# Reading expert offsets one register at a time, and moving the shared expert and the mixes around a mixture-of-experts loop

## The chip, the core and the metric

The kernel runs on one core of a Trainium2 chip. A core has five engines that run on their own and meet only through semaphores: TensorE (matmuls into PSUM), VectorE, ScalarE, GpSimd (here for indirect DMAs and a few elementwise operations) and SyncE (queues DMAs). In the profile they are PE (PEld for its weight loads), DVE, ACT, POOL and SP. Each has a sequencer, which works through its program in order: it passes work to the engine and handles register instructions itself. In the profile these are marked with a q (PEldq, DVEq, POOLq, SPq). The metric is the device time of one execution in microseconds (us), the median of several runs.

## The reference

Two transformer layers on x of shape (2, 1024, 256), each followed by a layer norm. The last step is the one that matters here, the feed-forward part of the second layer: a mixture of 8 experts of which each token takes the best 2, plus a shared expert.

```
scores = jax.nn.softmax(jnp.einsum('th,eh->te', xf, gate_w), axis=-1)
topk_w, topk_i = jax.lax.top_k(scores, K)
topk_w = topk_w / jnp.sum(topk_w, axis=-1, keepdims=True)
cw = jnp.zeros_like(scores).at[jnp.arange(T)[:, None], topk_i].add(topk_w)
g = jnp.einsum('th,ehi->eti', xf, wg)
u = jnp.einsum('th,ehi->eti', xf, wu)
hgated = jax.nn.silu(g) * u
eo = jnp.einsum('eti,eih->eth', hgated, wd)
y = jnp.einsum('te,eth->th', cw, eo)
shared = jax.nn.silu(xf @ sg) * (xf @ su) @ sd
return (y + shared).reshape(b, s, h)
```

Here K is 2, a token has 256 channels, an expert's inner size is 128 and the shared expert's is 256. The result is added to x, and the sum is normalised over the 256 channels.

## The kernel before

The attention and the quantised layer take the first 560 us and aren't touched. The part that counts is `tail`, the feed-forward of the second layer. It handles two batches (b = 0, 1) of 1024 tokens, that is four chunks c of 512 tokens, each in 4 tiles t of 128.

**Routing.** TensorE computes the logits (line 510), VectorE softmax and the top 2 (`choose`), TensorE ranks of the tokens within their expert (`ranks`), VectorE the row of each token in a list sorted by expert (`positions`). The list of a batch has NJ = 23 tiles of 128 rows, each with tokens of one expert only. GpSimd sends the tokens there (`send`, 16 indirect DMAs, into `x_rows`). `starts_at[b]` holds, for each of the 23 tiles, the column at which its expert's weights begin.

**The expert loop.** n runs over 46 tiles (23 per batch). For a tile, TensorE turns the tokens (`turn`, line 2243), multiplies by gate and up weights (`gate_up`, 2261), turns the product (`turn_h`, 2269) and multiplies by the down weights (`down`, 2275). Iteration n has the order gate_up(n), down(n-2), turn(n+2), turn_h(n-1). ScalarE copies the turned tokens (2176), does silu (2183) and keeps the result (`keep`, 2189); VectorE multiplies (`product`, 2339) and copies the turned product (`keep_h`, 2344). SyncE loads tiles eight ahead (2119) and stores results into `e_rows` (2124). gate_up and down address their weights by a register, `offset[n]`. These registers are filled by `starts(b)` at line 2250, once for each batch: the first time behind shared_down(0), the second inside iteration n = 12.

**The shared expert.** `shared(n)` (2218, n = 0 to 7, two per chunk) and `shared_down(c)` (2231) run on TensorE, with silu on ScalarE (2171), a product on VectorE (2325) and `shared_sum(c)` (2333), which adds the result to x. Chunks 0 and 1 have `shared` ahead of the loop, but only shared_down(0) is there; shared_down(1) and chunks 2 and 3 follow the loop.

**Gathering back.** GpSimd's `fetch(b)` (2156) brings each token's two expert rows into `picked`, 16 indirect DMAs a batch. It waits until all stores of the batch have landed, and fetch(1) also until all 16 mixes of batch 0 are done, since both use `picked`. VectorE's `mix(b, q, k)` (2354) adds them with their shares, q = 0 to 3 for pairs of tiles, k for the first and second choice. Half of the fetch is enough for q = 0 and 1. Then `statistics` (2361), a norm's `scale` (line 323 and the short operations after it) and `finish` (2366) end a batch, and SyncE stores it.

The order on each engine is the order in which the Python functions are called in the engine's program; no scheduler moves anything. `NT2` is 46, `NC` is 4, `BEFORE` a constant.

Of the kernel before, what the change touches and what calls it, by code (L numbers as in the profile page):

```python
# [16 lines left out]
C = 256  # L17
T = 1024
NB = 2
# [4 lines left out]
NC = NT // CT  # L24
# [5 lines left out]
EXPERTS = 8  # L30
INNER = 128
SHARED = 2
NJ = (2 * T + EXPERTS * (P - 1)) // P
# [36 lines left out]
def build(nc, a, out):  # L70
    ctx = ExitStack()
    with ctx:
# [2010 lines left out]
        def tail(route, bank_free):  # L2083
# [18 lines left out]
                return (4, 5) if e == 0 else (2, 3)  # L2102

            def down_bank(c):
                return 4 if c == NC - 1 else 0

            def summed(b):

# [97 lines left out]
            @on("tensor")  # L2206
            def _(pe):
                def shared(n):
                    c, e = n // 2, n % 2
                    if n >= 2:  # L2210
                        pe.wait_ge(s_mul_s, n - 1)
                    if n == 4:
                        pe.wait_ge(s_e, BEFORE + NT2)
                    if n == 5:
                        pe.wait_ge(s_h, BEFORE + NT2)
                    for bank, w in zip(shared_banks(e), (sg, su)):
                        for kk in range(2):
                            last = nc.tensor.matmul(ps[:, bank, :], w[:, kk, e * P:(e + 1) * P],  # L2218
                                                    xTs[c // 2][:, kk, c % 2 * CH:(c % 2 + 1) * CH],
                                                    start=kk == 0, stop=kk == 1)  # L2220
                    last.then_inc(s_gu_s, 1)

                def shared_down(c):
                    pe.wait_ge(s_mul_s, 2 * c + 2)
                    if c == 1:
                        pe.wait_ge(s_hT, BEFORE + NT2)
                    if c == 2:
                        pe.wait_ge(s_sum_s, 2)
                    for t in range(CT):
                        for e in range(SHARED):  # L2230
                            last = nc.tensor.matmul(ps[:, down_bank(c) + t // 2, t % 2 * C:(t % 2 + 1) * C],
                                                    shared_h[:, c % 2, e, t * P:(t + 1) * P], sd[:, e, :],
                                                    start=e == 0, stop=e == SHARED - 1)
                    last.then_inc(s_down_s, 1)

                def turn(n):
                    pe.wait_ge(s_in[n % 8], 16 * (len(loads[LOADED[n % 8]]) + n // 8 + 1))
                    if n == 0:
                        pe.wait_ge(s_sum_s, 1)
                    else:  # L2240
                        pe.wait_ge(s_xT, BEFORE + n)
                    for kk in range(2):
                        last = nc.tensor.transpose(ps[:, 0, kk * P:(kk + 1) * P],
                                                   x_slot[:, n % 8, kk * P:(kk + 1) * P], ident[:, :])
                    last.then_inc(s_tx, 1)

                def starts(b):

                    pe.wait_ge(route.s_starts, b + 1)
                    _, values = nc.values_load_multi_w_load_instructions(  # L2250
                        starts_at[b][0:1, 0:NJ], engines=(mybir.EngineType.PE,), min_val=0, max_val=(EXPERTS - 1) * C,
                        skip_runtime_bounds_check_because="VectorE takes the minimum with the last expert's offset")
                    for j in range(NJ):
                        offset[b * NJ + j] = values[j]

                def gate_up(n):
                    if n == 0:
                        pe.wait_ge(s_mul_s, 4)
                    pe.wait_ge(s_xT, BEFORE + n + 1)
                    for kk in range(2):  # L2260
                        last = nc.tensor.matmul(ps[:, 2 + n % 2, 0:C], xT_slot[:, n % 2, kk, :],  # L2261
                                                wgu[:, kk, bass.ds(offset[n], C)], start=kk == 0, stop=kk == 1)
                    last.then_inc(s_gu, 1)

                def turn_h(n):
                    pe.wait_ge(s_h, BEFORE + n + 1)
                    if n >= 1:
                        pe.wait_ge(s_hT, BEFORE + n)
                    nc.tensor.transpose(ps[:, 1, 0:P], h_slot[:, n % 2, :], ident[:, :]).then_inc(s_th, 1)

                def down(n):
                    pe.wait_ge(s_hT, BEFORE + n + 1)
                    if n >= 2:
                        pe.wait_ge(s_e, BEFORE + n - 1)
                    nc.tensor.matmul(ps[:, 4 + n % 2, 0:C], hT_slot[:, n % 2, :], wd[:, bass.ds(offset[n], C)],  # L2275
                                     start=True, stop=True).then_inc(s_d, 1)

                pe.wait_ge(s_shared_w, 16 * len(expert_weights["shared"]))
                shared(0)
                shared(1)  # L2280
                route.project(pe, 3, 0)
                bank_free(pe)
                route.project(pe, 3, 1)
                shared_down(0)
                starts(0)
                shared(2)
                shared(3)
                for m in (2, 3):
                    for kk in range(2):
                        route.turn(pe, m, kk)  # L2290
                route.logits(pe, 1)
                turn(0)
                turn(1)
                pe.wait_ge(s_expert_w, 16 * len(expert_weights["experts"]))
                for n in range(NT2 + 2):
                    if n < NT2:
                        gate_up(n)
                    if n == 3:
                        route.ranks(pe, 1)
                    if n == 12:  # L2300
                        starts(1)
                    if n >= 2:
                        down(n - 2)
                    if n + 2 < NT2:
                        turn(n + 2)
                    if 1 <= n <= NT2:
                        turn_h(n - 1)
                shared(4)
                shared_down(1)
                shared(5)  # L2310
                shared(6)
                shared_down(2)
                shared(7)
                shared_down(3)

            @on("vector")
            def _(dve):
# [28 lines left out]
                def mix(b, q, k):  # L2346

                    dve.wait_ge(s_back[b][q // 2], 16 * TPB)
                    if k == 0:
                        dve.wait_ge(s_sum_s, 2 * b + q // 2 + 1)  # L2350
                    else:
                        dve.wait_ge(s_mixed, 2 * TPB * b + 4 * q + 2)
                    for t in (2 * q, 2 * q + 1):
                        vec.scalar_tensor_tensor(out=summed(b)[:, t, :], in0=picked[:, k, t, :],  # L2354
                                                 scalar=share[:, k, b * TPB + t:b * TPB + t + 1], in1=summed(b)[:, t, :],
                                                 op0=ALU.mult, op1=ALU.add).then_inc(s_mixed, 1)
# [28 lines left out]
                        route.keep_turned(dve, m, kk)  # L2385
                route.shift(dve, 1)
                route.choose(dve, 1)
                for n in range(NT2 + 1):
                    if n < NT2:
                        product(n)  # L2390
                    if n >= 1:
                        keep_h(n - 1)
                    if n == 3:
                        route.positions(dve, 1)
                    if 36 <= n < 40:
                        mix(0, (n - 36) // 2, n % 2)
                    if n in (40, 41):
                        statistics(0, n - 40, 0)
                shared(4)
                shared_sum(1)  # L2400
                for k in range(2):
                    mix(0, 2, k)
                shared(5)
                for k in range(2):
                    mix(0, 3, k)
                statistics(0, 2, 1)
                shared(6)
                early = Norm(dve, NB, s_end, None, 0, 2)
                early.k.then(statistics(0, 3, 1))
                shared_sum(2)  # L2410
                early.scale()
                finish(0, 0, 0)
                shared(7)
                finish(0, 1, 1).then_inc(s_o, 1)
                for q in (0, 1):
                    for k in range(2):
                        mix(1, q, k)
                statistics(1, 0, 0)
                late = Norm(dve, NB + 1, s_end, None, 0)
                late.k.then(statistics(1, 1, 0))  # L2420
# [163 lines left out]
```

## Time and profile before

| | us |
|---|---|
| median of 3 runs | 724.39 |
| the three runs | 722.25, 724.39, 726.4 |
| profiled execution, device time | 726.4 |
| its span | 724.7 |
| TensorE busy in the span | 648.7 (90%) |
| VectorE, ScalarE, GpSimd busy | 391.6, 406.0, 234.7 |

The profiled execution is the slowest of the three runs, and its span is 1.7 us shorter than its device time. All times within the trace count from the start of the span. Busy shares are means over stages with different limits: what the change is worth must be read in the last 150 us.

### The profile page before, as it was taken

The page shows a single profiled execution, that of the slowest core. Times are in us where ns is not written, and L with a number is a line of the kernel's source. Part 1 is how long each engine was busy: PE and PEld are TensorE (multiplying, and loading weights), DVE is VectorE, ACT ScalarE, POOL GpSimd, SP SyncE.
Part 4 walks back from the last instruction along what each step waited for, and adds up shares of the span by engine and source line. Part 5 has one row for each costly group of instructions (what it writes and reads, how often), then busy time and mean ns, then how long its engine had stood idle before and what let it go on. Part 6 is the DMA issues. An engine that isn't in the chain of part 4 may idle for free.

```text
span 724.7 us, 11105 instructions
## 1 busy us (share of the span) xinstructions
PE 648.7 (90%) x3703; PEld 304.4 (42%) x3703; DVE 391.6 (54%) x977; ACT 406.0 (56%) x609; POOL 234.7 (32%) x254
## 2 busy tenths in 40 slices
PE   4998889999998979999979999999999988999970
PEld 1555522222432344445422222252434567788540
DVE  1478615433477696969451333337565644335377
ACT  1235677888677832544448888858765034555100
POOL 0002532445323223213442334514125405244071
PEclk9998599999999989879898999999989989999995
DMA  8600143333125700000414554525471306576142
GB/s 272 167 0 14 43 75 54 57 56 52 35 37 146 236 2 0 0 16 1 73 34 80 89 87 77 86 41 82 78 218 52 123 9 210 176 205 211 37 143 89
DMA packets 54714, 62.69 MB, mean 87 GB/s; under 512 B 10710, under 2 KB 41427, under 8 KB 54499
## 3 DMA queue, kind: packets, MB, share of 16 engines
q1 hardware_dynamic: 51579, 53.50, 31.8%
q0 software_dynamic: 3072, 8.39, 3.8%
q8 instruction: 34, 0.56, 0.3%
q14 instruction: 29, 0.24, 0.1%
HBM read 28.79 MB, written 18.35 MB: 65 GB/s over the span
## 4 chain that ended last, share of the span: by engine, by line
PE 53%; DVE 16%; SPq 13%; ACT 6%; issue 6%; DMA 3%; POOL 2%; POOLq 0%; DVEq 0%; ACTq 0%
PE ps L1390 13%; PE ps L1373 10%; PE ps L2261 5%; SPq L1086 4%; ACT probs L1467 4%; SPq L1093 3%; PE ps L2218 3%; PE ps L1770 3%; PE ps L2275 3%; SPq L1061 2%; PE ps L456 2%; PE ps L712 2%; DVE raw L1274 1%; POOL parts_mem L2156 1%; PE ps L1757 1%
## 5 line engine op out<-in xcount | busy, mean ns | idle before, releaser
L1467 ACT ACTIVATE probs<-ps 128x1024 f32<-128x1024 f32 (+1 forms) x320 | 276.1, 961 | 77.9 <-PE ps L1373 77.4
L1373 PE MATMUL ps<-ops_mem 99*128 99x512 bf16 (+3 forms) x768 | 166.5, 338 | 14.3 <-issue 6.7
L1390 PE MATMUL ps<-probs,vstat 128*32 128x512 f32 (+3 forms) x1536 | 168.8, 512 | 7.8 <-DVE raw L1274 6.2
L1476 POOL TENSOR_SCALAR_AFFINE_SELECT probs<-probs 128x512 f32<-128x512 f32 x128 | 85.3, 666 | 220.6 <-ACT probs L1467 220.0
L1373 PEld LDWEIGHTS ps<-ops_mem 99*128 99x128 bf16 x768 | 58.5, 99 | 161.3 <-ACT probs L1467 85.5
L1274 DVE COPY raw<-ps 128x512 f32<-128x512 f32 x32 | 22.1, 690 | 145.7 <-PE ps L1390 145.6
L1390 PEld LDWEIGHTS ps<-probs,vstat 128*32 128x32 f32 x1536 | 31.4, 109 | 72.0 <-issue 49.9
L2156 POOL DMA_INDIRECT parts_mem<-e_rows,w1qkv x32 | 32.3, 1010 | 55.5 <-DVE yT L2354 27.5
L2261 PE MATMUL ps<-parts_mem,probs 128*128 x184 | 48.6, 388 | 0.0
L630 POOL DMA_INDIRECT x_rows<-xres,w1qkv x32 | 32.5, 1015 | 41.6 <-DVE w1qkv L614 32.6
L887 POOL TENSOR_TENSOR parts_mem<-parts_mem 128x512 bf16<-128x512 f32 x12 | 13.8, 1158 | 70.5 <-DVE probs L956 57.5
L1770 PE MATMUL ps<-ops_mem,w1qkv 128*128 128x512 f32 x64 | 36.4, 697 | 0.1
L1932 POOL TENSOR_TENSOR parts_mem<-probs,parts_mem 128x512 bf16<-128x512 f32 x16 | 18.5, 1166 | 50.6 <-ACT parts_mem L1898 50.6
L2261 PEld LDWEIGHTS ps<-parts_mem,probs 128*128 128x128 f32 x184 | 32.3, 196 | 2.6
L712 PE MATMUL ps<-yT,probs 128*128 128x512 f32 x48 | 26.5, 679 | 7.2 <-DMA yT<-in_xT 7.2
L816 ACT COPY ops_mem<-ps 128x512 f32<-128x512 f32 x12 | 7.0, 586 | 44.7 <-PE ps L736 44.7
L2275 PE MATMUL ps<-parts_mem,probs 128*128 x92 | 27.9, 384 | 4.0 <-DVE probs L2344 2.4
L2339 DVE TENSOR_TENSOR probs<-probs,ps 128x128 f32<-128x128 f32 x46 | 13.1, 286 | 32.8 <-ACT probs L2183 32.3
L2183 ACT ACTIVATE probs<-ps 128x128 f32<-128x128 f32 x46 | 12.8, 278 | 25.5 <-PE ps L2261 25.5
L2171 ACT ACTIVATE probs<-ps 128x512 f32<-128x512 f32 x8 | 4.8, 597 | 39.6 <-PE ps L2218 39.6
L1286 DVE TENSOR_TENSOR yT<-raw,den 128x512 f32<-128x512 f32 x32 | 26.0, 811 | 1.1
L1281 DVE STREAM_TRANSPOSE den<-raw 128x512 f32<-128x512 f32 x32 | 22.6, 708 | 3.6 <-DMA yT<-in_zeros 3.0
(212 smaller groups left out, 921.8 us busy)
## 6 DMA issues: line engine op xcount, KB each, us to landing
ops_mem<-parts_mem SPq DMA_DIRECT2D x276, 64.0 KB
x_rows<-in_blank SPq DMA_DIRECT2D x2, 2944.0 KB, 16.4
vres<-x_rows SPq DMA_DIRECT2D x46, 128.0 KB, 2.3
e_rows<-probs SPq DMA_DIRECT2D x46, 128.0 KB, 2.1
ops_mem<-parts_mem SPq DMA_DIRECT2D x66, 32.0 KB
yT<-in_xT SPq DMA_DIRECT2D x4, 512.0 KB, 7.9
xres<-in_x SPq DMA_DIRECT2D x1, 2048.0 KB, 14.7
rope<-in_rope SPq DMA_DIRECT2D x1, 1024.0 KB
```

The lines of the kernel that those rows point to most:

```text
L630: nc.gpsimd.indirect_dma_start(out=x_rows[b], out_offset=bass.IndirectOffsetOnAxis(ap=slots[b][:, k * TPB + t:k * TPB + t + 1], axis=0), i ...
L712: last = nc.tensor.matmul(ps[:, A + AT[m, n] % 2, :], w0qkv[:, kk, n * P:(n + 1) * P], xT0[:, kk, m * CH:(m + 1) * CH], start=kk == 0, sto ...
L1086: sp.dma_start(qT[n * HD:n * HD + HD, buf, j::2, :], tq[32 * g + HD * j:32 * g + HD * j + HD, Q_PARTS[n], :, toks]).then_inc(s, 16)
L1274: nc.vector.tensor_copy(raw[:, :], ps[:, AV, :]).then_inc(s_taken, 1)
L1373: last = nc.tensor.matmul(ps[:, bank, o:o + CH - lo], kT[0:KDIM, buf, h if kh == GH else 0, kt * P:(kt + 1) * P], qT[0:KDIM, buf, h, c * C ...
L1390: last = nc.tensor.matmul(ps[32 * h:32 * h + 32, AV, lo:CH], vstat[:, i % 2, kt, h if kh == GH else 0, :], probs[:, s % PRING, h, 0:CH - l ...
L1467: nc.scalar.activation(o, banks, ACT.Exp, scale=score_scale).then_inc(s_exp, 1)
L1476: nc.gpsimd.affine_select(out=block_, in_=block_, compare_op=ALU.is_ge, fill=0.0, base=0, pattern=[[0, GH], [1, P]], channel_multiplier=-1 ...
L1770: last = nc.tensor.matmul(ps[:, A + n % 2, :], w1qkv[:, kk, n * P:(n + 1) * P], xT1[:, kk, :], start=kk == 0, stop=kk == 1)
L2156: nc.gpsimd.indirect_dma_start(out=picked[:, k, t, :], out_offset=None, in_=e_rows[b], in_offset=bass.IndirectOffsetOnAxis(ap=slots[b][:, ...
L2261: last = nc.tensor.matmul(ps[:, 2 + n % 2, 0:C], xT_slot[:, n % 2, kk, :], wgu[:, kk, bass.ds(offset[n], C)], start=kk == 0, stop=kk == 1)
L2275: nc.tensor.matmul(ps[:, 4 + n % 2, 0:C], hT_slot[:, n % 2, :], wd[:, bass.ds(offset[n], C)], start=True, stop=True).then_inc(s_d, 1)
```

## The change

Four things are moved or written in another way.

1. `starts` reads one value per instruction with `value_load` instead of all 23 of a batch in one. It is called ahead of gate_up(n) where n % NJ % 8 is 0, for up to 8 values each. The calls behind shared_down(0) and in iteration 12 are gone.
2. shared_down(1) moves from behind the loop to behind the logits, ahead of the first turn, and its sum on VectorE ahead of the loop. Its result lies in banks 4 and 5 now, so down(0) and down(1), which use them, wait for that sum.
3. The 8 mixes of batch 0 stand in iterations 31 to 38 of VectorE's loop, and its statistics in 39 to 42. Before, 4 mixes stood in iterations 36 to 39, half of the statistics in 40 and 41, and the rest behind the loop.
4. Behind the loop, TensorE runs shared, shared, shared_down for chunk 2 and then for chunk 3. VectorE scales and finishes batch 0 right after shared(4), and takes shared(5), the sum of chunk 2 and shared(6) after that.

```
             def down_bank(c):
-                return 4 if c == NC - 1 else 0
+                return 0 if c % 2 == 0 else 4
...
                 def shared_down(c):
                     pe.wait_ge(s_mul_s, 2 * c + 2)
-                    if c == 1:
+                    if c == 2:
                         pe.wait_ge(s_hT, BEFORE + NT2)
-                    if c == 2:
-                        pe.wait_ge(s_sum_s, 2)
...
-                def starts(b):
-
-                    pe.wait_ge(route.s_starts, b + 1)
-                    _, values = nc.values_load_multi_w_load_instructions(
-                        starts_at[b][0:1, 0:NJ], engines=(mybir.EngineType.PE,), min_val=0, max_val=(EXPERTS - 1) * C,
-                        skip_runtime_bounds_check_because="VectorE takes the minimum with the last expert's offset")
-                    for j in range(NJ):
-                        offset[b * NJ + j] = values[j]
+                def starts(n):
+
+                    b, j = n // NJ, n % NJ
+                    if j == 0:
+                        pe.wait_ge(route.s_starts, b + 1)
+                    for m in range(j, min(j + 8, NJ)):
+                        offset[b * NJ + m] = pe.value_load(starts_at[b][0:1, m:m + 1], min_val=0, max_val=(EXPERTS - 1) * C)
 
                 def gate_up(n):
-                    if n == 0:
-                        pe.wait_ge(s_mul_s, 4)
                     pe.wait_ge(s_xT, BEFORE + n + 1)
...
                 def down(n):
                     pe.wait_ge(s_hT, BEFORE + n + 1)
-                    if n >= 2:
+                    if n < 2:
+                        pe.wait_ge(s_sum_s, 2)
+                    else:
                         pe.wait_ge(s_e, BEFORE + n - 1)
...
                 shared_down(0)
-                starts(0)
                 shared(2)
                 shared(3)
...
                 route.logits(pe, 1)
+                shared_down(1)
                 turn(0)
                 turn(1)
                 pe.wait_ge(s_expert_w, 16 * len(expert_weights["experts"]))
                 for n in range(NT2 + 2):
+                    if n < NT2 and n % NJ % 8 == 0:
+                        starts(n)
                     if n < NT2:
                         gate_up(n)
                     if n == 3:
                         route.ranks(pe, 1)
-                    if n == 12:
-                        starts(1)
...
-                shared(4)
-                shared_down(1)
-                shared(5)
-                shared(6)
-                shared_down(2)
-                shared(7)
-                shared_down(3)
+                for c in (2, 3):
+                    shared(2 * c)
+                    shared(2 * c + 1)
+                    shared_down(c)
...
                 route.choose(dve, 1)
+                shared_sum(1)
+                MIX = NT2 - 15
                 for n in range(NT2 + 1):
...
-                    if 36 <= n < 40:
-                        mix(0, (n - 36) // 2, n % 2)
-                    if n in (40, 41):
-                        statistics(0, n - 40, 0)
+                    if MIX <= n < MIX + 8:
+                        mix(0, (n - MIX) // 2, (n - MIX) % 2)
+                    if MIX + 8 <= n < MIX + 12:
+                        q = n - MIX - 8
+                        stats_done = statistics(0, q, q // 2)
+                        if q == 3:
+                            early = Norm(dve, NB, s_end, None, 0, 2)
+                            early.k.then(stats_done)
                 shared(4)
...
                 early.scale()
                 finish(0, 0, 0)
-                shared(7)
                 finish(0, 1, 1).then_inc(s_o, 1)
+                shared(5)
+                shared_sum(2)
+                shared(6)
                 for q in (0, 1):
                     for k in range(2):
                         mix(1, q, k)
+                shared(7)
                 statistics(1, 0, 0)
```

On TensorE, from shared_down(0) to the first gate_up, this stood in a row before (2218 shared, 495 the router's turns, 510 the logits, 2243 turn, 2261 gate_up with the register instruction that forms its address):

```order
L2231 MATMUL ps<-parts_mem,probs 128x256 x8
L2250 TENSOR_LOAD w1qkv
L2218 MATMUL ps<-rope,parts_mem 128x512 x8
L495 MATMUL ps<-ident,xres 128x128 x16
L510 MATMUL ps<-gatew,yT 128x8 x16
L2243 MATMUL ps<-ident,vres 128x128 x4
L2261 ISA
L2261 MATMUL ps<-parts_mem,probs 128x256
```

In the same place of the changed kernel, from the logits on (2229 shared_down, 2241 turn, 2251 the new load), stands:

```order
L510 MATMUL ps<-gatew,yT 128x8 x16
L2229 MATMUL ps<-parts_mem,probs 128x256 x8
L2241 MATMUL ps<-ident,vres 128x128 x4
L2251 TENSOR_LOAD w1qkv
L2251 ISA x2
L2251 TENSOR_LOAD w1qkv
L2251 ISA x2
```

The load of 23 values has gone from between matmuls; a second shared_down stands behind the logits, and behind the two first turns a load with two register instructions, eight times over (twice shown). The same group, of 8 or 7, stands at five more places of the loop, each time ahead of a gate_up.

On VectorE, from the last keep_h of the loop (2344) on, this stood in a row before (2325 shared, 2333 shared_sum, 2354 mix, 2361 statistics):

```order
L2344 COPY probs<-ps 128x128 x2
L2325 TENSOR_TENSOR probs<-probs,ps 128x512
L2333 TENSOR_TENSOR yT<-ps,xres 128x1024
L2354 SCALAR_TENSOR_TENSOR yT<-parts_mem,w1qkv,yT 128x256 x4
L2325 TENSOR_TENSOR probs<-probs,ps 128x512
L2354 SCALAR_TENSOR_TENSOR yT<-parts_mem,w1qkv,yT 128x256 x4
L2361 BN_STATS stats<-yT 128x6 x2
L2325 TENSOR_TENSOR probs<-probs,ps 128x512
L2361 BN_STATS stats<-yT 128x6 x2
```

In the changed kernel shared(4) and the scale come first, and then, on VectorE (2360 finish, 2319 shared, 2327 shared_sum, 2348 mix, 2355 statistics):

```order
L328 SCALAR_TENSOR_TENSOR norm_small<-mean_vars,norm_small 128x8
L2360 TENSOR_SCALAR yT<-yT,mean_vars,norm_small 128x256 x8
L2319 TENSOR_TENSOR probs<-probs,ps 128x512
L2327 TENSOR_TENSOR xres<-ps,xres 128x1024
L2319 TENSOR_TENSOR probs<-probs,ps 128x512
L2348 SCALAR_TENSOR_TENSOR xres<-parts_mem,w1qkv,xres 128x256 x8
L2319 TENSOR_TENSOR probs<-probs,ps 128x512
L2355 BN_STATS stats<-xres 128x6 x4
```

The mixes of batch 0 (into yT) have left this stretch; its finish comes ahead of shared(5), and the mixes of batch 1 (into xres) behind shared(6).

## Rows read from the trace of the kernel before

**Rows 1.** The page's header.

```profile
span 724.7 us, 11105 instructions
```

**Rows 2.** The chain that ended last: start us, us, what.

```profile
675.14 3.67 PE ps L2218 x8
...
709.43 2.78 DMA parts_mem<-e_rows,w1qkv
```

**Rows 3.** Single lines: duration ns min/median/max, first and last start us.

```profile
L2250 PEldq TENSOR_LOAD <-w1qkv x2: 2242/2494/2746, 569.6 to 613.1; - x2
...
L1200 PEldq TENSOR_LOAD <-flag x1: 317/317/317, 374.0 to 374.0; - x1
...
L1201 PEldq COMPARE_BRANCH  x2: 3341/3564/3786, 81.5 to 374.7; - x2
...
L803 PEldq TENSOR_LOAD <-flag x1: 492/492/492, 76.4 to 76.4; - x1
...
L1191 DVEq TENSOR_LOAD <-flag x2: 325/467/609, 85.2 to 374.4; - x2
```

**Rows 4.** Timeline of TensorE around iteration 12: start us, us, what, [idle before].

```profile
611.99 1.03 PE L2261 MATMUL ps<-parts_mem,probs 128*128 x4
...
613.61 1.03 PE L2261 MATMUL ps<-parts_mem,probs 128*128 x4
616.19 0.69 PE L2275 MATMUL ps<-parts_mem,probs 128*128 x2 [1.55 <-issue]
```

**Rows 5.** Timeline of TensorE ahead of the loop.

```profile
570.01 3.62 PE L2231 MATMUL ps<-parts_mem,probs 128*128 128x256 f32 x16
...
584.60 4.71 PE L510 MATMUL ps<-gatew,yT 128*128 128x8 f32 x32 [0.79 <-DVE yT L502]
...
591.13 1.91 PE L2261 MATMUL ps<-parts_mem,probs 128*128 x4
...
595.09 0.33 PE L2269 MATMUL ps<-ident,probs 128*128 128x128 f32 x1 [0.23 <-DVE probs L2339]
```

**Rows 6.** Timeline of TensorE; busy by stretch (PE PEld DVE ACT POOL, PEclk, DMA).

```profile
378.18 2.29 PE L1373 MATMUL ps<-ops_mem 99*128 99x512 bf16 x7 [3.84 <-issue]
...
698.90 5.41 PE L2231 MATMUL ps<-parts_mem,probs 128*128 128x256 f32 x16 [2.88 <-DVE probs L2325]
...
588.00:592.00 4.00, 3.15 (x14) 2.60 (x14) 1.84 (x13) 1.13 (x4) 0.00 (x0) 0.50 0.12 33
612.00:616.00 4.00, 2.64 (x15) 1.99 (x13) 1.18 (x5) 1.71 (x6) 3.09 (x4) 1.00 0.87 274
700.00:704.00 4.00, 4.00 (x13) 3.20 (x11) 2.41 (x7) 0.00 (x0) 2.99 (x3) 0.60 0.80 250
382.00:386.00 4.00, 4.00 (x22) 0.79 (x23) 0.00 (x0) 1.75 (x3) 1.91 (x3) 0.53 0.64 103
```

**Rows 7.** Timelines of GpSimd and VectorE, and landing times of line 2156.

```profile
641.44 1.05 POOL L2156 DMA_INDIRECT parts_mem<-e_rows,w1qkv  x1 [18.83 <-DMA e_rows<-probs]
...
658.21 0.87 DVE L2354 SCALAR_TENSOR_TENSOR yT<-parts_mem,w1qkv,yT 128x256 f32<-128x256 f32 x2
...
689.68 1.00 POOL L2156 DMA_INDIRECT parts_mem<-e_rows,w1qkv  x1 [27.52 <-DVE yT L2354]
...
DMA to landing us min/median/max: 2.7/3.8/5.3
```

**Rows 8.** Timeline of VectorE after the loop.

```profile
679.48 0.69 DVE L2325 TENSOR_TENSOR probs<-probs,ps 128x512 f32<-128x512 f32 x1 [5.73 <-ACT probs L2171]
...
693.82 0.63 DVE L323 BATCH_NORM_AGGREGATE mean_vars<-stats 128x2 f32<-128x6 f32 x8
...
696.74 1.51 DVE L2366 TENSOR_SCALAR yT<-yT,mean_vars,norm_small 128x256 f32<-128x256 f32 x4
...
701.69 3.64 DVE L2354 SCALAR_TENSOR_TENSOR xres<-parts_mem,w1qkv,xres 128x256 f32<-128x256 f32 x8 [1.49 <-DMA parts_mem<-e_rows,w1qkv]
...
712.24 3.64 DVE L2354 SCALAR_TENSOR_TENSOR xres<-parts_mem,w1qkv,xres 128x256 f32<-128x256 f32 x8
```

More of the change, by code:

```diff
@@ L2394, in _ @@
                         route.positions(dve, 1)
-                    if 36 <= n < 40:
-                        mix(0, (n - 36) // 2, n % 2)
-                    if n in (40, 41):
-                        statistics(0, n - 40, 0)
-                shared(4)
[L2400 to L2410, printed above, removed]
+                    if MIX <= n < MIX + 8:
[6 more added lines that the diff above has]
+                            early.k.then(stats_done)
+                shared(4)
                 early.scale()
                 finish(0, 0, 0)
-                shared(7)
                 finish(0, 1, 1).then_inc(s_o, 1)
+                shared(5)
+                shared_sum(2)
+                shared(6)
                 for q in (0, 1):
```

## The prediction, made before the run

> **What bounds the kernel now.** I read the views in this order: the page's header, the chain of the work that ended last for the end of the program, the timeline of TensorE in the expert loop, the answers on single lines for the sequencer's loads, and the stretch table for the granted clock. The change lies wholly in the last 150 us, so only that stretch matters. There the chain runs through three stages.
>
> First, the start of the expert loop. TensorE does the logits (4.71 us), then the first two turns; gate_up(0) begins at 591.13, and the first turn_h, the point from which the loop runs evenly, stands at 595.09 [rows 5]. Second, the loop: TensorE is busy without gaps, gate_up of one tile at 611.99 and of the next at 613.61, a period of 1.62 us for each of 46 tiles [rows 4]. Third, the end: the shared expert from 675.14, and GpSimd's fetch of batch 1, which starts only at 689.68, when the mixes of batch 0 have freed `picked`, and issues its last gather at 709.43 [rows 2, 7]; VectorE then mixes, normalises and stores (712.24 to the end of the span at 724.7) [rows 1, 8].
>
> **The change, part by part.**
>
> *Register loads.* Before, the 23 offsets of a batch came in one load: 2.24 and 2.75 us [rows 3]. The second one was issued at 613.1, behind gate_up(12), so it ended at 615.85; the next matmul started at 616.19, where 614.47 (613.61 plus 0.86) was due [rows 4]: 0.34 us pass from load to matmul, and the whole load cost 1.7 us. The first one, at 569.6, lay under 16 queued matmuls and cost nothing [rows 3, 5].
>
> After, each offset has a load of its own with two instructions behind it. The trace has this form once on TensorE with nothing else going on (line 1200): load 317 ns from 374.0, then the two instructions, and the branch behind them at 374.7 [rows 3]. So one value takes about **0.7 us**, 0.38 of it outside the load. 8 values take 5.6 us, 7 take 4.9. TensorE's sequencer goes through its program in order, so everything behind a group on that engine waits: gate_up, down, the turns; then ScalarE (silu, keep), VectorE (product) and SyncE's stores.
>
> There are six groups, at n = 0, 8, 16, 23, 31 and 39 (8, 8, 7, 8, 8, 7 values). Five lie at the top of a running loop. In the times of [rows 4], a group in front of the gate_up of 613.61 would be issued at about 612.9 (gate_up's own pushes are no longer ahead of it), end at 618.5, and let the matmul start at 618.8: **5.2 us** lost for 8 values, 4.5 for 7. Sum: 3 x 5.2 + 2 x 4.5 = **+24.6**. The load at n = 12 that goes gives **-1.7**.
>
> *Start of the loop.* shared_down(1) now stands behind the logits. Sixteen of its matmul records take 3.6 us at full clock [rows 5], but the clock is at half (0.50) in 588 to 592 [rows 6], so I take it to run from 589.3 to 595.1. turn(0), ScalarE's copy and turn(1) follow, and the sequencer reaches the first group near 596.0. Its 5.6 us have only turn(1) beside them. gate_up(0) starts at 601.9; two gate_ups of 0.87 and two turns of 0.43 later, at 604.5, stands turn_h(0): **+9.4** against 595.09. VectorE's shared_sum(1) and the waits of down(0) and down(1) for it end long before that; nothing waits for them. The removed wait of gate_up(0) for s_mul_s 4 was already met, as the wait of shared_down(1) for the same count shows: nothing. GpSimd's sends of batch 1 shift with the loop and have more time than before.
>
> *The clock.* Each group leaves TensorE idle for nearly 5 us. Two idles of this trace show what follows: after one of 3.84 us (to 378.18) the clock is at 0.53 in 382 to 386, and after one of 2.88 us (to 698.90) at 0.60 in 700 to 704. The idle of 1.55 us at 616.19 left it at 1.00 [rows 4, 6]. At half clock the loop's matmuls take twice as long: the four records of one gate_up take 1.91 us at 591.13 and 1.03 at 613.61 [rows 4, 5]. The same shared_down takes 5.41 us instead of 3.62, a loss of 1.8 us [rows 5, 6]. I take 1.8 for each of the six groups: **+10.8**. From below it is 0 (no fall), from above 3.6, twice the loss just measured, if the clock stays down for longer.
>
> *Mixes of batch 0 in the loop.* They now start at n = 31 instead of 36. They need the fetch of batch 0: its 16 gathers start at 641.44, at the pace of batch 1's (19.8 us from the first at 689.68 to the last at 709.43) the last is issued at 661.2, and a gather takes 2.7 to 5.3 us to land, so the second half is there at about 665 [rows 2, 7]. The mix that needs it now stands at n = 35, one tile before the 658.21 of [rows 7], so 656.6 plus the group at n = 31 (5.2, with the clock 7.0): 661.8 to 663.6. VectorE waits 1.4 to 3.2 us, of which TensorE has about one tile's slack: **+1**, between 0 and 3.
>
> *The end.* The last e_rows store lands about 2 us after the loop, so the fetch of batch 1 may start near 677.5 instead of 689.68: 12 us earlier. That much comes out only if VectorE is ready. It isn't, by its new order. Without the loop's shift: shared(4) from 679.48 to 680.2, the scale 2.9 (693.82 to 696.74 before), both finishes 3.0 (at 686.1), shared(5) to 686.8 [rows 8]. shared_down(2) waits for that one, at 3.5 us or more; then shared(6) on TensorE (3.6), ScalarE (0.7 from TensorE's end at 678.8 to 679.48) and VectorE (0.7), to 695.3 [rows 2, 8]. Mixes 3.6 and shared(7) 0.7 lead to 699.6; statistics, scale, sum and finish, 6.9 (701.69 to 712.24 less the mixes), to 706.5; and what takes 12.4 us from 712.24 ends at 718.9 against 724.7 [rows 1, 8]. TensorE is idle in that order from 682.3 to 686.8, so shared_down(2) may run at half clock (+1.8). Gain **-4**, at most -12 (gathers decide), at least 0.
>
> **The sum:** 9.4 + 24.6 - 1.7 + 10.8 + 1 - 4 = +40. The profiled execution took 726.4 us, 1.7 more than its span of 724.7 and 2.0 more than the median of the three runs, 724.39. So a like execution would take 766, and the median that I predict is **764 us**.
>
> **Rivals.**
>
> A. *The loads cost what I say, but the clock holds.* For it: the short idles of 1.5 us didn't lower it. Against: every idle of [rows 6] did. Price: -10.8, so 753 us.
>
> B. *A value costs more than 0.7 us.* The line 803 on TensorE, beside running matmuls, shows a load of 492 ns, VectorE's line 1191 up to 609 ns [rows 3]; with 0.38 around it that is 0.87 to 0.99 us. In the groups TensorE is mostly idle, which is why I take 317 ns. Price: 46 x 0.17 to 0.29, so 772 to 777 us.
>
> The Trainium skill ("DMA: Bandwidth & Descriptors", section "Latency and other measured facts") gives a tensor_load a floor of about 600 ns. The 317 and 492 ns of TensorE's two rows lie under it, so the measurement decides; by the page the sum would be near B's upper end.
>
> C. *The instructions behind a load overlap with the next load.* Then a value costs its 317 ns and a little, say 0.4 us. No row has two loads in a row, so it can't be excluded; but each of the three instructions starts only after the one before has ended. Price: 46 x -0.3 = -14, with less idle for the clock: 744 to 750 us.
>
> D. *Faster: the loads hide or pipeline as the words of a single load do.* In one load a further word costs about 0.09 us ((2242 - 317) / 22) [rows 3]; if separate loads came at that rate, a group would take 0.7 us and lie under the matmuls still queued. Then remain shared_down(1) in the start (+3.7), the load saved (-1.7) and the end (-6 or so, no idles): 720 us. It decides from about 0.15 us per value down. Against it: all single-value rows are at 0.7 or over.
>
> **How the numbers follow.** Forecast 0.55 (755 to 775), A 0.13, B 0.17, C 0.09, D 0.06. Faster by over 0.5% needs D: 0.05. Within 0.5%, about what a measurement of this kernel can tell from no change, needs a state between C and D: 0.02. Slower: 0.93. The range takes in A, B and the upper part of C, and the clock's bounds partly: 745 to 782 us.
>
> **What would show it.** On line 2251, 46 loads on TensorE's queue; the start of one to the start of the next tells the price of a value (0.7, or 0.4, or 0.9). In the timeline of TensorE six idles of 4 to 5 us ahead of gate_up, and rows of the stretch table with a clock below 1 behind them; between them still 1.62 us a tile. The first turn_h about 9 us later against 595.09. The last loop matmul near 718 instead of 674. In the end GpSimd's second fetch starting 2 to 3 us behind the last store, and VectorE's mix of batch 1 waiting for its own shared(6), not for a gather. I would be wrong in the main if the idles were under 2 us each, or if the clock never fell.

## The result, and the profile after

The changed kernel takes 763.42 us (median of 4 runs, 761.03 to 766.96), the kernel before 725.31 us in the same rounds (4 runs). The ratio is 1.054, with a 95% interval of 1.048 to 1.060.

The page's header and busy line of the changed kernel:

```profile
span 759.9 us, 11243 instructions
PE 661.4 (87%) x3703; PEld 314.1 (41%) x3703; DVE 391.0 (51%) x977; ACT 406.2 (53%) x609; POOL 235.0 (31%) x254
```

The span grew by 35.2 us, and TensorE's busy time by 12.7 us with the same 3703 matmuls: they ran slower, and the rest is idle time. The answer on the line of the new loads (duration ns min/median/max, first and last start):

```profile
L2251 PEldq TENSOR_LOAD <-w1qkv x46: 294/301/561, 591.4 to 696.1; - x46
L2251 PEldq FUSED_REGOPS  x46: 146/146/152, 591.7 to 696.5; - x46
L2251 PEldq SEQ_ASSERT  x46: 18/18/18, 591.9 to 696.7; - x46
```

A load takes 0.30 us like that of [rows 3]. The first group goes from 591.4 to the gate_up of 596.63: 5.2 us for 8 values, 0.65 for one. Now TensorE's timeline around the six groups; this answers to [rows 4, 5]:

```profile
578.20 6.13 PE L510 MATMUL ps<-gatew,yT 128*128 128x8 f32 x32 [0.79 <-DVE yT L502]
584.18 6.28 PE L2229 MATMUL ps<-parts_mem,probs 128*128 128x256 f32 x16
...
596.63 2.07 PE L2256 MATMUL ps<-parts_mem,probs 128*128 x4 [4.98 <-issue]
...
600.37 0.27 PE L2264 MATMUL ps<-ident,probs 128*128 128x128 f32 x1
...
617.38 2.07 PE L2256 MATMUL ps<-parts_mem,probs 128*128 x4 [4.87 <-issue]
...
637.46 2.07 PE L2256 MATMUL ps<-parts_mem,probs 128*128 x4 [3.79 <-issue]
...
656.94 1.37 PE L2256 MATMUL ps<-parts_mem,probs 128*128 x4 [4.50 <-issue]
...
676.35 2.07 PE L2256 MATMUL ps<-parts_mem,probs 128*128 x4 [4.47 <-issue]
...
696.84 2.07 PE L2256 MATMUL ps<-parts_mem,probs 128*128 x4 [4.07 <-issue]
...
713.59 7.10 PE L2218 MATMUL ps<-yT,parts_mem 128*128 128x512 f32 x16 [0.55 <-ACT probs L2189]
725.16 5.41 PE L2229 MATMUL ps<-parts_mem,probs 128*128 128x256 f32 x16 [4.47 <-DVE probs L2319]
```

```profile
620.00:624.00 4.00, 4.00 (x15) 3.23 (x14) 0.70 (x4) 1.49 (x5) 3.08 (x4) 0.56 0.49 164
...
676.00:680.00 4.00, 3.65 (x10) 3.02 (x11) 0.34 (x2) 0.91 (x3) 3.08 (x4) 0.50 0.36 105
696.00:700.00 4.00, 3.16 (x9) 2.52 (x10) 0.29 (x1) 0.47 (x2) 0.00 (x0) 0.50 0.00 0
```

The end, on GpSimd and VectorE; this answers to [rows 7, 8]:

```profile
715.95 1.00 POOL L2156 DMA_INDIRECT parts_mem<-e_rows,w1qkv  x1 [30.25 <-DMA e_rows<-probs]
...
735.49 1.13 POOL L2156 DMA_INDIRECT parts_mem<-e_rows,w1qkv  x1 [0.30 <-issue]
```

```profile
721.59 2.92 DVE L2360 TENSOR_SCALAR yT<-yT,mean_vars,norm_small 128x256 f32<-128x256 f32 x8
724.44 0.67 DVE L2319 TENSOR_TENSOR probs<-probs,ps 128x512 f32<-128x512 f32 x1
730.61 1.23 DVE L2327 TENSOR_TENSOR xres<-ps,xres 128x1024 f32<-128x1024 f32 x1 [5.50 <-PE ps L2229]
...
735.27 3.63 DVE L2348 SCALAR_TENSOR_TENSOR xres<-parts_mem,w1qkv,xres 128x256 f32<-128x256 f32 x8
...
747.51 3.63 DVE L2348 SCALAR_TENSOR_TENSOR xres<-parts_mem,w1qkv,xres 128x256 f32<-128x256 f32 x8
```

The fetch of batch 1 now follows the last store, 2.4 us behind the start of the shared expert at 713.59, where it was 14.5 behind (675.14 to 689.68). But its last gather is issued at 735.49, and the mixes that need it run only at 747.51: VectorE's finishes hold up shared(5) at 724.44, TensorE is idle 4.47 us for it, and its shared_down(2) then takes 5.41 us, its time at half clock.

Counted between the same events, so that the stretch before (6.4 us shorter in this execution) drops out (the three differences add up to +41.7):

| stretch | before | after | difference | forecast |
|---|---|---|---|---|
| logits to turn_h(0) | 584.60 to 595.09 | 578.20 to 600.37 | +11.7 | 9.4 + 1.8 = +11.2 |
| turn_h(0) to shared(4) | to 675.14 | to 713.59 | +33.2 | 24.6 + 9.0 - 1.7 + 1 = +32.9 |
| shared(4) to the end | to 724.7 | to 759.9 | -3.2 | -4 |

### The profile page after: what moved, and what is told of

It reads as the page before. It is cut to its first block, busy times and chain, and to the rows that moved or that the text cites. A ratio compares the mean times of both kernels' runs of the same rounds, so it can differ in the third digit from the quotient of the medians.

```text
span 759.9 us, 11243 instructions
## 1 busy us (share of the span) xinstructions
PE 661.4 (87%) x3703; PEld 314.1 (41%) x3703; DVE 391.0 (51%) x977; ACT 406.2 (53%) x609; POOL 235.0 (31%) x254
## 4 chain that ended last, share of the span: by engine, by line
PE 57%; DVE 14%; SPq 10%; issue 8%; ACT 5%; DMA 3%; POOL 2%; DVEq 0%; POOLq 0%; ACTq 0%
PE ps L1390 13%; PE ps L1373 11%; PE ps L2256 4%; PE ps L1770 4%; ACT probs L1467 3%; SPq L1086 3%; PE ps L2218 3%; PE ps L2229 3%; PE ps L1783 2%; PE ps L2272 2%; SPq L1061 2%; SPq L1093 2%; PE ps L456 2%; DVE raw L1274 2%; POOL parts_mem L2156 2%
## 5 line engine op out<-in xcount | busy, mean ns | idle before, releaser
L1390 PE MATMUL ps<-probs,vstat 128*32 128x512 f32 (+3 forms) x1536 | 167.1, 508 | 7.7 <-DVE raw L1274 6.5
L2256 PE MATMUL ps<-parts_mem,probs 128*128 x184 | 56.6, 437 | 26.7 <-issue 26.7
L2256 PEld LDWEIGHTS ps<-parts_mem,probs 128*128 128x128 f32 x184 | 36.4, 220 | 31.7 <-issue 28.1
L1932 POOL TENSOR_TENSOR parts_mem<-probs,parts_mem 128x512 bf16<-128x512 f32 x16 | 18.5, 1164 | 49.5 <-ACT parts_mem L1898 49.5
L2272 PE MATMUL ps<-parts_mem,probs 128*128 x92 | 30.9, 420 | 2.8 <-DVE probs L2338 2.8
L2229 PE MATMUL ps<-parts_mem,probs 128*128 128x256 f32 x64 | 20.7, 495 | 6.6 <-DVE probs L2319 6.6
```

The lines of the kernel that those rows point to most:

```text
L1390: last = nc.tensor.matmul(ps[32 * h:32 * h + 32, AV, lo:CH], vstat[:, i % 2, kt, h if kh == GH else 0, :], probs[:, s % PRING, h, 0:CH - l ...
```

## Experiments

My theory: the six groups of loads cost what the table says, by the sequencer's order and the clock behind the idles; the moves hardly matter. The rival: the moves themselves.

### The loads alone, the moves alone

`loads_only` is the kernel before with the new `starts(n)` and its calls; its line in the loop:

```
+                    if n < NT2 and n % NJ % 8 == 0:
+                        starts(n)
```

> The kernel before, with only the register loads written one value at a time in six groups; shared_down(1), the mixes and the end stand as before. If the groups are the cause (my theory): five groups in the running loop 24.6, the first one about 4.4 in the start (5.6 less the wait for VectorE's choice), the saved load -1.7, half clock about 11: 725 + 38 = 763 us, 757 to 769. If instead the moved shared_down(1) and the new waits of down made the changed kernel slow, this one stays near 735 us.

Measured: 763.36 us (760.56 to 764.49, 4 runs), ratio 1.052 (1.045 to 1.060). The loads alone give a loss of the same size, 38 us.

`moves_only` is the changed kernel with `starts(0)` and `starts(1)` as before:

```
                 shared_down(0)
+                starts(0)
...
+                    if n == 12:
+                        starts(1)
```

> The changed kernel, with the two loads of 23 values back in their old places; all moves stay. My theory: shared_down(1) in the start costs 4 to 5 us, the end gives back 4 to 7 (TensorE and VectorE wait for each other there, so not the 12 that GpSimd's earlier fetch allows): 725 us, 720 to 727. If the moves are a good part of the loss, 740 or more.

Measured: 733.36 us (724.55 to 735.21, 10 runs), ratio 1.010 (1.006 to 1.014). That is 8 us above the kernel before, neither my theory's size (725 us) nor the rival's (740 or more). TensorE's timeline, and VectorE's, of this run:

```profile
655.11 0.69 PE L2273 MATMUL ps<-parts_mem,probs 128*128 x2 [3.53 <-DVE probs L2340]
...
666.53 0.69 PE L2273 MATMUL ps<-parts_mem,probs 128*128 x2 [4.66 <-DVE probs L2340]
```

```profile
653.62 0.95 DVE L2350 SCALAR_TENSOR_TENSOR yT<-parts_mem,w1qkv,yT 128x256 f32<-128x256 f32 x2 [4.20 <-DMA parts_mem<-e_rows,w1qkv]
...
665.11 0.88 DVE L2350 SCALAR_TENSOR_TENSOR yT<-parts_mem,w1qkv,yT 128x256 f32<-128x256 f32 x2 [5.39 <-DMA parts_mem<-e_rows,w1qkv]
```

The stretch table behind the two idles:

```profile
655.00:659.00 4.00, 3.89 (x21) 3.39 (x22) 3.44 (x11) 1.85 (x6) 3.37 (x3) 1.00 0.52 150
667.00:670.00 3.00, 3.00 (x11) 2.43 (x9) 1.62 (x6) 0.99 (x3) 0.00 (x0) 0.53 0.30 87
```

VectorE stands in a mix (line 2350 here), in iteration 31 and again in 35, until the gathers of batch 0 have landed; TensorE's down waits for keep_h behind it. The two iterations are 3.8 and 5.1 us longer than 1.62. The clock stayed at 1.00 behind the idle of 3.53 us and fell only behind that of 4.66, which made the next iteration 1.5 us longer. In the changed kernel the loads hold the loop back while the gathers go on, and only 1.1 us of this wait is left. So the two parts don't add: 38 for the loads and 8 for the moves give 38 together, as far as 4 runs each can tell.

### What a value costs, and what the clock costs

`no_check` leaves out the two instructions behind each load (values are still clamped by VectorE):

```
-                        offset[b * NJ + m] = pe.value_load(starts_at[b][0:1, m:m + 1], min_val=0, max_val=(EXPERTS - 1) * C)
+                        _, values = nc.values_load_multi_w_load_instructions(
+                            starts_at[b][0:1, m:m + 1], engines=(mybir.EngineType.PE,), min_val=0, max_val=(EXPERTS - 1) * C,
...
+                        offset[b * NJ + m] = values[0]
```

> The changed kernel with each single-value load written without the two register instructions behind it. If a value's 0.68 us are 0.30 for the load and 0.38 for what follows it, a value falls to about 0.37 us: 46 x 0.31 = 14 us less, and shorter idles (2 us) spare some of the clock: 744 us, 738 to 750. If the load itself is what the sequencer waits for and the two instructions ran beside it, the time stays above 757 us.

Measured: 749.24 us (742.83 to 753.78, 4 runs), ratio 1.036 (1.028 to 1.044), 14 us less than the changed kernel and 5 more than expected. The loads take 305 ns as before, from one start to the next it is 0.36 us instead of 0.64, and the idle ahead of gate_up(0) falls from 4.98 to 2.73 us: 0.28 us a value lies in the two instructions, so nothing of them runs beside the next load. With shorter groups the wait in the mix is back, an idle of 3.5 us in one iteration, which takes up a part of the gain.

`warm` gives TensorE work for the time of the loads; the result of this work isn't used:

```
                     if n < NT2 and n % NJ % 8 == 0:
+                        for _ in range(4):
+                            nc.tensor.matmul(ps[:, 6, :], ident[:, :], xTs[1][:, 0, 0:CH], start=True, stop=True)
                         starts(n)
```

> The changed kernel with four more matmuls of 128x512 (3.4 us of work, their result is not used) ahead of each of the six groups, so that TensorE works while its sequencer loads. If the idles pull the clock down and the half clock is worth 1.8 us a group: the idles shrink to some 1.5 us, the clock stays at 1.00, and the time falls by about 10 us, to 753 us, though more is computed. If the clock doesn't depend on these idles, or its fall cost nothing beside the loads, the time stays at 763 or grows.

Measured: 757.62 us (751.49 to 760.08, 4 runs), ratio 1.044 (1.035 to 1.052); 5.8 us less than the changed kernel, with 24 matmuls more. Its stretch table behind the second and the fifth group, and its timeline:

```profile
620.00:624.00 4.00, 4.00 (x23) 3.51 (x22) 1.16 (x4) 1.85 (x6) 3.08 (x4) 1.00 0.53 169
...
674.00:678.00 4.00, 4.00 (x24) 3.49 (x23) 2.56 (x8) 1.89 (x7) 3.08 (x4) 1.00 0.52 158
```

```profile
619.68 1.12 PE L2256 MATMUL ps<-parts_mem,probs 128*128 x4 [1.86 <-issue]
...
688.04 0.82 PE L2272 MATMUL ps<-parts_mem,probs 128*128 x2 [3.62 <-DVE probs L2340]
```

The clock stays at 1.00 behind both groups, and a gate_up takes 1.12 us. The groups themselves take as long as before (iterations of 5.9 to 7.1 us with one, 5.6 to 6.7 in the changed kernel); the time saved lies behind them. So TensorE's idles there are what pulled the clock down, and it cost real time. Of the 10 us expected some 4 went to the mix, which waits again now that the loop is faster (688.04).

### The same loads, spread

`loads_spread` is the kernel before, with 46 checked single loads, one per iteration:

```
                     if n < NT2:
                         gate_up(n)
+                    if n + 1 < NT2:
+                        start(n + 1)
```

> The kernel before with the same 46 single-value loads, checks included, but one per iteration, behind gate_up(n) for tile n + 1, instead of six groups; the first one stands where the first load of 23 values stood. If a load costs only where it is longer than the work already queued (in the profile before, 2.75 us of load cost 1.7, so 0.9 to 1.0 were covered), each 0.7 us is covered, the load at n = 12 no longer costs anything, and the time is 723 us, 720 to 727. If the sequencer has no spare time in an iteration, 46 x 0.7 = 31 us are lost again: 755 us; half of that would be seen as a period above 1.62 us.

Measured: 722.8 us (715.27 to 724.76, 10 runs), ratio 0.998 (0.994 to 1.002). Its line on the loads:

```profile
L2252 PEldq TENSOR_LOAD <-w1qkv x46: 297/309/768, 568.3 to 667.2; - x46
```

Its iterations take 1.62 to 1.73 us, but for those that wait or work at half clock in the kernel before too. As many loads, with as many checks, as in `loads_only`, and no loss: 40.6 us lie between the two places. What costs is not the load but its length against the work that is queued ahead of it.

### Where the gain of the moves went

`late_mix` is `moves_only` with later mixes:

```
-                MIX = NT2 - 15
...
+                    if n in (36, 37, 38, 39):
+                        mix(0, (n - 36) // 2, n % 2)
+                    if n in (40, 41):
+                        statistics(0, n - 40, 0)
+                    if n in (42, 43, 44, 45):
+                        mix(0, (n - 38) // 2, n % 2)
```

> moves_only with the mixes of batch 0 later: q = 0 and 1 in iterations 36 to 39 as before, q = 2 and 3 in 42 to 45, their statistics behind the loop. moves_only lost 3.8 us and 5.1 us in two iterations in which VectorE stood in a mix for a gather, and the clock fell behind them. If the mixes' place is the cause, both steps go back to 1.62 us: about 10 us less than moves_only, 723 us, 719 to 727. If the gathers or the moved shared_down(1) are the cause whatever the place, the time stays at 733.

Measured: 722.7 us (718.72 to 730.8, 11 runs), ratio 1.000 (0.996 to 1.005): 10.7 us less than `moves_only`. The mixes' place was its loss: from the first turn_h to shared(4) it takes 79.8 us, `moves_only` 90.5. The expectation has the clock fall behind both idles; only the second did that.

`late_five` has `shared(5)` behind `early.scale()` instead of behind `finish(0, 1, 1)`.

> late_mix with shared(5) on VectorE right behind the scale instead of behind both finishes of batch 0. In the changed kernel TensorE is idle 4.5 us there, waiting for shared(5), and shared_down(2) then runs at half clock. If that chain decides the end, 2.9 us of the idle go, with some of the half clock: 4 us less than late_mix, 719 us. If the gathers of batch 1 decide the end, the time doesn't change from late_mix.

Measured: 720.59 us (715.02 to 723.78, 11 runs), ratio 0.997 (0.993 to 1.000). TensorE's idle ahead of shared_down(2) is 1.55 us instead of 4.24. The median is 2.1 us under that of `late_mix`, where 4 was expected; runs that scatter by 9 to 12 us don't tell this from nothing. In the traces the stretch from shared(4) to the end takes 43.5 us against 44.4, and in that of `late_five` the two shared of chunk 2 happened to lose 1.7 us to the clock (8.80 against 7.11 us).

`combined` is that with the second load of 23 in pieces:

```
-                    if n == 12:
-                        starts(1)
+                    if n in (12, 14, 16, 18):
+                        starts(1, 3 * n - 36, min(3 * n - 30, NJ))
```

> late_five with the second load of 23 values in four pieces of 5 or 6, in iterations 12, 14, 16 and 18. Each piece takes some 0.8 us (0.32 plus 0.09 per further word) and lies under the queued matmuls: the 1.7 us lost in iteration 12 go, nothing else changes: 717 us, 714 to 722.

Measured: 719.46 us (708.37 to 723.06, 5 runs), too few and too scattered for an interval; not told apart from `late_five`. Its line on the loads says that the expectation was wrong at the root:

```profile
L2248 PEldq TENSOR_LOAD <-w1qkv x5: 1111/1295/2231, 567.4 to 626.4; - x5
```

The five loads are that of 23 values (2231 ns) and the four pieces: three took 1.11 to 1.30 us and one 2.08, where 0.8 was expected. Their four iterations take 1.97, 2.73, 1.90 and 1.95 us instead of 1.62, together 2.1 us more, as much as the one load of 23 costs in `late_five` (3.60 instead of 1.62). So the 1.7 us didn't go.

`scale_first` puts together what worked: spread loads, late mixes, and

```
+                early.scale()
                 shared(4)
-                early.scale()
                 finish(0, 0, 0)
```

> late_mix with the loads one per iteration, as in loads_spread, and with VectorE's scale of batch 0 ahead of shared(4), in the 5.7 us in which VectorE waits there anyway. The finishes of batch 0 then lie between shared(4) and shared(5), and shared(5) is no longer late. If VectorE's order is what keeps the end from using the earlier fetch: TensorE's idle ahead of shared_down(2) goes (4.2 us in late_mix), with the half clock behind it, and the load at n = 12 (1.7) too: 723 - 4 - 2 - 1.7 = 715 us, 711 to 719. If the gathers of batch 1 decide the end, only the 1.7 us show: 721 us.

Measured: 718.39 us (714.85 to 723.4, 12 runs), ratio 0.993 (0.990 to 0.997). It is faster than the kernel before by 5.4 us (and by 45 than the changed one), in its range, though 3 us above the 715 expected. TensorE's line ahead of shared_down(2), first in `late_mix`, then here:

```profile
684.35 5.21 PE L2229 MATMUL ps<-parts_mem,probs 128*128 128x256 f32 x16 [4.24 <-DVE probs L2321]
...
684.31 3.72 PE L2229 MATMUL ps<-parts_mem,probs 128*128 128x256 f32 x16 [1.41 <-DVE probs L2319]
```

`down_in_loop` is `scale_first` with shared_down(1) in iteration 7, into banks 6 and 7:

```
-                shared_down(1)
...
+                    if n == 7:
+                        pe.wait_ge(route.s_emptied, 2 * len(USES))
+                        shared_down(1)
```

> scale_first with shared_down(1) out of the start of the loop: it runs in iteration 7, into banks 6 and 7, its sum on VectorE in iteration 10. Behind the logits it ran at half clock, and the loop started 5.2 us later than before the change (73.8 against 68.5 us behind batch 0's logits). In the loop its 16 records cost 3.5 us at full clock: 1.7 us less than scale_first, 713 us. If the start is bound by VectorE's choice of experts rather than by TensorE, moving it gives nothing back, and the time is 3.5 us more than scale_first's.

Measured: 717.81 us (714.36 to 721.82, 12 runs), ratio 0.993 (0.990 to 0.997), the same as `scale_first`. Counted from the logits of batch 1, `scale_first` is 4.4 us later at gate_up(0) but only 2.7 at gate_up(3): here iterations 0 and 1 ran at half clock (gate_up takes 1.92 us instead of 1.11 and 1.03) and lost 1.7 us of the gain, with no idle of TensorE up to the first turn_h, so VectorE's choice isn't what held it there. In the loop shared_down(1) costs 3.4. Neither of the two expectations' sizes came.

The profiled executions, cut at the same events as in the table above, show where each kernel gains and loses:

| kernel | logits to turn_h(0) | turn_h(0) to shared(4) | shared(4) to the end |
|---|---|---|---|
| before | 10.5 | 80.1 | 49.6 |
| `loads_only` | 15.9 | 114.3 | 49.5 |
| `moves_only` | 14.4 | 90.5 | 47.1 |
| changed | 22.2 | 113.2 | 46.3 |
| `late_mix` | 16.1 | 79.8 | 44.4 |
| `scale_first` | 14.5 | 78.5 | 41.6 |
| `down_in_loop` | 11.5 | 81.7 | 41.6 |

So shared_down(1), moved ahead, costs 3 to 6 us in either place, and the end gives back 2.5 us with the moves alone and 8 in the order of `scale_first`. The 1.6 us that `scale_first` gains in the loop are mostly those of the spread loads (78.8 us in `loads_spread`), not of the moves.

## Why the prediction was right, and where it wasn't

- **A value's price.** Forecast 0.7 us from one row; measured 0.65. It is what sets the loss, and the sequencer's order carried it to the whole loop as forecast. Groups in the running loop lengthened their iterations by 5.0, 4.0, 4.7, 4.6 and 4.2 us, 22.5 in all against 24.6. Rivals B, C and D needed 0.87 or more, 0.4, or 0.1; `no_check` shows that the instructions behind the load don't overlap.
- **The clock.** It fell behind all six groups. In the five of the loop it cost 11.9 us (iterations at 3.4 to 2.4 us instead of 1.62), 2.4 each and not 1.8: mis-sized, from one shared_down whose time at half clock was shorter. The groups came out 2.1 us below the forecast and the clock 2.9 above; that the stretch fits within 0.3 us is luck. Rival A is out by the trace, and `warm` shows the cause.
- **The start.** +11.7 against +11.2, and this too fits better than its terms. shared_down(1) took 6.28 us at half clock, near the 5.8 forecast. But 1.4 us of the 11.7 are the logits', 6.13 us against 4.71: they stand ahead of everything that was moved, and take from 4.6 to 6.1 us in the other traces. The first group took 5.2 us instead of 5.6, and the half clock behind it cost 1.1 instead of 1.8 (3.74 us from gate_up(0) to turn_h(0), where the forecast without the clock had 2.6).
- **The mixes.** +1 with the loads in place; VectorE waited 1.1 us and iteration 37 took 0.6 us more, right. But the step "rival D" kept only 3.7, -1.7 and -6 for the moves without the loads, that is 720 us, and left out that the mixes lose their cover: `moves_only` took 733. Of D's other terms, the start came out at 3.9 us, the end at -2.5. The prediction had the wait in view and didn't ask what it would be without the groups.
- **The end.** -3.2 against -4, by the chain it named: the finishes, shared(5), shared_down(2) at half clock. With VectorE's order changed in `scale_first`, TensorE's idle there fell from 4.24 to 1.41 us and the stretch from 44.4 to 41.6.
- **The median.** 764 forecast, 763.42 measured: +38.1 us against the 725.31 of the same rounds. The forecast sum was 40, the three stretches give 41.7, and the profiled executions differ by 35.2, because the stretch ahead, which wasn't changed, was 6.4 us shorter this time: over all traces of these kernels the logits start anywhere from 577.1 to 585.3. The groups and the clock were the cause, as forecast; a match within 1 us is luck.
- The Trainium skill's floor of about 600 ns for a tensor_load ("DMA: Bandwidth & Descriptors", section "Latency and other measured facts") is not what these loads show: 294 ns at the least and 301 as the median of 46 in the changed kernel, with only a few above 600, the longest 833 in `loads_only`.

## What to carry to other kernels

A register load holds everything behind it on its engine, but costs time only beyond the work already queued: here 0.7 us per iteration of 1.62 was free, and the same loads in groups of 8 cost 38 us. So count the length of a run of sequencer instructions, not their sum, and look in the trace whether the clock has fallen behind an idle. And when a step is moved earlier, ask what it waits for in a version in which everything else is fast: a slow part can hide that the place is wrong.

## What the runs showed of the hardware that I had not expected

- In the running loop a load of 5 or 6 values took 1.1 to 1.3 us, once 2.1, where the rows outside the loop had led me to 0.8. Loads of 23 took 2.2 us ahead of the loop and 2.7 to 3.0 in it, single ones 0.29 to 0.83 us. So a price from one place doesn't hold in another; what lengthens a load there isn't shown.
- In the changed kernel the granted clock was at half behind each of the six idles of 3.8 to 5.0 us ahead of a gate_up. In `warm`, from iteration 0 on, it stayed at 1.00 behind the idles of 0.7 to 1.9 us in the same places, and in the loop fell only with the 3.62 us of the mix at 688.04.
- The length of one idle doesn't decide it: in `moves_only` the clock stayed at 1.00 behind 3.53 us, and in `no_check` it was at half behind 2.23 us (a gate_up of 2.07 us at 643.61).
